# Latent attention on eight cores: eight input tiles, inputs asked for first, a smaller fill, and projections in halves

### What is the reference?

```python
x = x + attn_a(layernorm(x), ...)      # 16 heads, latent rank 256, causal, 8 x 4096 x 1024
x = x + ffn(layernorm(x), ...)         # rank 256, 4096 hidden
x = x + attn_b(layernorm(x), ...)      # window of 256
x = x + ffn(layernorm(x), ...)

def attn_a(x, W_DQ, W_UQ, W_QR, W_DKV, W_UK, W_UV, W_KR, W_O):
    c_q  = x @ W_DQ;   Qc = c_q @ W_UQ;  Qr = rope(c_q @ W_QR)
    c_kv = x @ W_DKV;  Kc = c_kv @ W_UK; V = c_kv @ W_UV
    Kr = rope(x @ W_KR)                # one for all heads
    scores = clip([Qc, Qr] @ [Kc, Kr].T, -80, 80)
    weights = softmax(causal(scores) / sqrt(96))
    return (weights @ V) @ W_O
```

### What was edited?

In the latent part SyncE asks for the first four input tiles before the small constants, the input tiles become eight, and the copies of the rotated keys go into the queue three chunks later. GpSimd loads the up-weights after the first four tiles' statistics, and fills only the middle third of each value buffer: the first buffer at the start, the second when all tiles are normalised. ScalarE no longer waits for the fills; TensorE waits for them ahead of the attention. In the attention each side projection is split into two halves (for keys and queries the two halves of the sum over the latent rank, for values the two row tiles), and the halves are spread over the pair's steps at even distances, from step 4 on.

```diff
 def pair_sides(NC, p):
...
-    spots = [(c, 3) for c in range(NC)] * 2
-    more = [(c, u) for c in range(1, NC) for u in range(6, 4 * c + 4, 2)]
-    n = len(todo) - len(spots)
-    spots += [more[(2 * i + 1) * len(more) // (2 * n)] for i in range(n)]
+    units = sum(4 * c + 4 for c in range(NC)) - 8
     sides = {}
-    for spot, unit in zip(sorted(spots), todo):
-        sides.setdefault(spot, []).append(unit)
+    for i, unit in enumerate(todo):
+        for half in range(2):
+            sides.setdefault(4 + (2 * i + half) * units // (2 * len(todo)), []).append(unit + (half,))
     return sides
...
         def sync_program(e):
-            for name, dst in smalls:
-                e.dma_start(out=dst[:], in_=DT[name]).then_inc(sem["const_ld"], 16)
             def load_x(i):
-                if i >= 4:
-                    e.wait_ge(sem["xn"], i - 3)
-                e.dma_start(out=xa[i % 4][:], in_=xv[i]).then_inc(sem["xa_ld%d" % (i % 4)], 16)
+                if i >= 8:
+                    e.wait_ge(sem["xn"], i - 7)
+                e.dma_start(out=xa[i % 8][:], in_=xv[i]).then_inc(sem["xa_ld%d" % (i % 8)], 16)
...
+            for c in range(NC):
+                for t in range(4):
+                    load_x(4 * c + t)
+                if c == 0:
+                    for name, dst in smalls:
+                        e.dma_start(out=dst[:], in_=DT[name]).then_inc(sem["const_ld"], 16)
+                load_tab(c)
+                if c >= 3:
+                    copy_part(c - 3)
+            for c in range(max(0, NC - 3), NC):
+                copy_part(c)
...
-                    for kind, cc, i in SIDES[p].get((c, u), []):
+                    for kind, cc, i, half in SIDES[p].get(g % GP, []):
                         b = 6 + side % 2
-                        side += 1
-                        take(b)
+                        side += half
+                        if half == 0:
+                            take(b)
                         if kind == "K":
-                            keys(b, p + 1, cc).then_inc(sem["k_ps"], 1)
-                            drained[b] = ("k_sb", p * NC + cc + 1)
+                            ins = keys(b, p + 1, cc, (half,))
+                            if half:
+                                ins.then_inc(sem["k_ps"], 1)
+                                drained[b] = ("k_sb", p * NC + cc + 1)
...
             for w in ("wdkv", "wdq", "wkr"):
                 weights(w, "w_lat")
-            for w in ("wuk", "wuq", "wuv"):
-                weights(w, "w_up")
+            def ones(b):
+                e.memset(VB[b][:].rearrange("p (m x j) -> p m x j", m=64, x=3)[:, :, 1, :], 1.0
+                         ).then_inc(sem["ones_set"], 1)
+            ones(0)
+            e.wait_ge(sem["ones_set"], 1)
             e.wait_ge(sem["const_ld"], 16 * len(smalls))
             for t in range(4):
                 spread(t)
-            for b in range(2):
-                e.memset(VB[b][:], 1.0).then_inc(sem["ones_set"], 1)
+            for w in ("wuk", "wuq", "wuv"):
+                weights(w, "w_up")
...
+                    e.wait_ge(sem["kr_sb"], c + 1)
+            e.wait_ge(sem["xn"], nt)
+            ones(1)
+            e.wait_ge(sem["ones_set"], 2)
```

More of the change, by code:

```diff
@@ L273, in build @@
         assert _[0] <= mid + 32768 + 6 * 2048 + 8192
+        put, _ = lay(late)
+        xa += [put("xa%d" % i, D, F32) for i in range(4, 8)]
         put, posB = lay()
@@ L318, in build @@
         sems("ln_st", "ln_mv", "ln_ve", "ln_rstd", "xn", "t_ps", "xnT_a", "xnT_d")
-        sems("xa_ld0", "xa_ld1", "xa_ld2", "xa_ld3", "xnT0", "w_lat", "w_up")
+        sems(*["xa_ld%d" % i for i in range(8)], "xnT0", "w_lat", "w_up")
         for c in range(NC):
@@ L388, in load_tab, with copy_part @@
                 e.dma_start(out=tab[:, cs], in_=DT["tab"][:, cs]).then_inc(sem["tab_ld%d" % c], 16)
[L390 to L397, removed]
+            def copy_part(c):
                 cs = slice(c * 512, c * 512 + 512)
@@ L524, in tensor_program, with keys @@
             e.wait_ge(sem["const_ld"], 16 * len(smalls))
-            def keys(b, p, c):
-                for k in range(2):
+            def keys(b, p, c, ks=(0, 1)):
+                for k in ks:
                     ins = e.matmul(bank(b), W["wuk"][:, k * 1024 + p * 128:k * 1024 + p * 128 + 128],
@@ L530, in keys, with queries @@
                 return ins
-            def queries(b, hd, c):
-                for k in range(2):
+            def queries(b, hd, c, ks=(0, 1)):
+                for k in ks:
                     ins = e.matmul(bank(b), W["wuq"][:, k * 2048 + hd * 128:k * 2048 + hd * 128 + 128],
@@ L537, in queries, with vals @@
                 return ins
-            def vals(b, q, c, hf):
-                for t in range(2):
+            def vals(b, q, c, hf, ts=(0, 1)):
+                for t in ts:
                     for k in range(2):
@@ L614, in tensor_program @@
                     ins.then_inc(sem["sc_ps"], 1)
-                    for kind, cc, i in SIDES[p].get((c, u), []):
+                    for kind, cc, i, half in SIDES[p].get(g % GP, []):
                         b = 6 + side % 2
-                        side += 1
-                        take(b)
+                        side += half
+                        if half == 0:
+                            take(b)
                         if kind == "K":
-                            keys(b, p + 1, cc).then_inc(sem["k_ps"], 1)
-                            drained[b] = ("k_sb", p * NC + cc + 1)
+                            ins = keys(b, p + 1, cc, (half,))
+                            if half:
+                                ins.then_inc(sem["k_ps"], 1)
+                                drained[b] = ("k_sb", p * NC + cc + 1)
                         elif kind == "Q":
-                            queries(b, 2 * (p + 1) + i, cc).then_inc(sem["q_ps"], 1)
-                            drained[b] = ("q_sb", 2 * (p * NC + cc) + i + 1)
-                        else:
-                            vals(b, (p + 1) // 2, cc, i).then_inc(sem["v_ps"], 1)
-                            drained[b] = ("v_sb", 2 * (p // 2 * NC + cc) + i + 1)
+                            ins = queries(b, 2 * (p + 1) + i, cc, (half,))
+                            if half:
+                                ins.then_inc(sem["q_ps"], 1)
+                                drained[b] = ("q_sb", 2 * (p * NC + cc) + i + 1)
+                        else:
+                            ins = vals(b, (p + 1) // 2, cc, i, (half,))
+                            if half:
+                                ins.then_inc(sem["v_ps"], 1)
+                                drained[b] = ("v_sb", 2 * (p // 2 * NC + cc) + i + 1)
                 if g >= LAG:
@@ L865, in turned @@
                        in_=bankbf(b).rearrange("p (k j) -> p k j", k=8)).then_inc(sem["xnT_a"], 1)
-            e.wait_ge(sem["ones_set"], 2)
             for g, (kind, c, i) in enumerate(FIRST):
@@ L1060, in vector_program @@
                     L = c * 4 + 4 + i
-                    e.wait_ge(sem["xa_ld%d" % (L % 4)], 16 * (L // 4 + 1))
-                    moments(L, xa[L % 4])
+                    e.wait_ge(sem["xa_ld%d" % (L % 8)], 16 * (L // 8 + 1))
+                    moments(L, xa[L % 8])
                     if i:
-                        normalise(L - 1, xa[(L - 1) % 4])
+                        normalise(L - 1, xa[(L - 1) % 8])
                 elif kind == "KR":
                     if c + 1 < NC:
-                        normalise(c * 4 + 7, xa[3])
+                        normalise(c * 4 + 7, xa[(c * 4 + 7) % 8])
                     cs = slice(c * 512, c * 512 + 512)
@@ L1085, in vector_program @@
                     p, c, u, nk = A2U[g]
-                    for kind, cc, i in SIDES[p].get((c, u), []):
+                    for kind, cc, i, half in SIDES[p].get(g % GP, []):
                         b = 6 + side % 2
-                        side += 1
+                        side += half
+                        if half == 0:
+                            continue
                         if kind == "K":
```

### Where does the old version spend its time?

How to read it: one execution, slowest core, us unless ns; L and a number is a source line. 1 busy time by engine, 2 the same in 40 slices (tenths; PEclk the granted TensorE clock), 3 DMA queues, 4 the chain that set the end, 5 groups by cost and what they waited for, 6 DMA issues and landing times.

```text
span 3176.5 us, 52313 instructions; the slowest of 8 cores (3162.0 to 3176.5 us)
## 1 busy us (share of the span) xinstructions
PE 2814.8 (89%) x14752; PEld 1220.7 (38%) x14752; DVE 1804.7 (57%) x3648; ACT 2021.8 (64%) x2564; POOL 762.6 (24%) x1035
## 2 busy tenths in 40 slices
PE   1778898989898989887999977999999998599999
PEld 0433333333333333333444433444444443244444
DVE  4556677666766676654544533566666655244543
ACT  0459999999899999994445442455555554145455
POOL 4221111111111110202312220223323322344431
PEclk9889999999999999998999997999999996599999
DMA  5320000000000000441423231111111101303231
GB/s 111 125 80 8 8 8 7 9 8 8 8 8 8 8 8 8 75 112 44 88 106 126 80 116 40 31 39 33 31 40 33 33 11 39 119 21 120 87 118 75
DMA packets 73423, 161.77 MB, mean 51 GB/s; under 512 B 8640, under 2 KB 42304, under 8 KB 73024
## 3 DMA queue, kind: packets, MB, share of 16 engines
q1 hardware_dynamic: 67392, 138.50, 12.6%
q0 software_dynamic: 5760, 19.93, 3.8%
HBM read 126.02 MB, written 50.33 MB: 56 GB/s over the span
## 4 chain that ended last, share of the span: by engine, by line
PE 77%; DVE 7%; ACT 7%; issue 4%; DMA 2%; POOL 2%; SPq 1%; DVEq 0%; ACTq 0%; POOLq 0%
PE psum L612 15%; PE psum L642 13%; PE psum L663 7%; PE psum L696 7%; PE psum L686 7%; ACT pt L902 6%; PE psum L763 4%; PE psum L744 3%; PE psum L828 3%; PE psum L753 2%; PE psum L789 2%; PE psum L785 2%; PE psum L675 2%; PE psum L807 2%; DMA xa<-x 2%
## 5 line engine op out<-in xcount | busy, mean ns | idle before, releaser
L902 ACT ACTIVATE pt<-psum 128x1024 bf16<-128x1024 f32 (+3 forms) x1152 | 1033.1, 949 | 79.3 <-PE psum L612 75.5
L612 PE MATMUL psum<-QB,KB 128*128 128x512 bf16 (+3 forms) x2304 | 645.3, 361 | 110.9 <-ACT pt L902 102.5
L642 PE MATMUL psum<-pt,VB 128*128 128x512 bf16 (+3 forms) x2304 | 644.3, 361 | 27.3 <-DVE accs L1121 13.5
L1106 DVE TENSOR_SCALAR pt<-pt 128x1024 bf16<-128x1024 bf16 x896 | 437.6, 497 | 343.1 <-ACT pt L902 341.6
L940 ACT ACTIVATE hid<-psum,b_s 128x512 bf16<-128x512 f32 x512 | 350.2, 688 | 341.7 <-PE psum L686 336.3
L1325 POOL TENSOR_TENSOR atn<-accs,lnd 64x512 bf16<-64x512 f32 x128 | 169.9, 1327 | 1071.2 <-ACT lnd L915 1047.1
L1216 DVE TENSOR_REDUCE mx<-psum 128x1 f32<-128x384 f32 (+2 forms) x512 | 255.1, 540 | 233.4 <-PE psum L789 214.7
L612 PEld LDWEIGHTS psum<-QB,KB 128*128 128x128 bf16 x2304 | 176.7, 96 | 474.4 <-issue 390.2
L642 PEld LDWEIGHTS psum<-pt,VB 128*128 128x128 bf16 x2304 | 214.4, 97 | 282.7 <-issue 68.3
L1006 ACT ACTIVATE pc<-psum 128x1024 bf16<-128x1024 f32 (+2 forms) x192 | 190.4, 992 | 202.5 <-PE psum L811 202.5
L686 PE MATMUL psum<-pl,W_v 128*128 128x512 bf16 x1024 | 304.2, 379 | 1.9 <-DVE pl L1155 1.9
(11 more groups left out here) (116 smaller groups left out, 3702.2 us busy)
## 6 DMA issues: line engine op xcount, KB each, us to landing
xa<-x SPq DMA_DIRECT2D x32, 512.0 KB, 5.6
att<-aD SPq DMA_DIRECT2D x16, 1024.0 KB, 6.5
xr<-x SPq DMA_DIRECT2D x32, 512.0 KB, 7.2
x2D<-xr SPq DMA_DIRECT2D x32, 512.0 KB, 2.7
xc<-x2D SPq DMA_DIRECT2D x32, 512.0 KB, 3.7
xr<-x2D SPq DMA_DIRECT2D x32, 512.0 KB, 7.0
out<-xr SPq DMA_DIRECT2D x32, 512.0 KB, 2.7
aD<-atn SPq DMA_DIRECT2D x64, 128.0 KB, 1.9
```

Source lines behind the costliest of these rows:

```text
L612: ins = e.matmul(bank((g % 2) * 2 + h, o, 512), KB[s][h][:, u * 128:u * 128 + 128], QB[s][h][:, c * 512 + o:c * 512 + 512], start=True, st ...
L642: ins = e.matmul(bank(4 + h, o, 512), VB[p // 2 % 2][:, vo + h * 64:vo + h * 64 + 128], pt[(g - LAG) % 6][:, h * 512 + o:h * 512 + 512], s ...
L902: e.activation(out=pt[g % 6][:].rearrange("p (h j) -> p h j", h=2)[:, :, o:512], in_=psum[:, (g % 2) * 1024:(g % 2) * 1024 + 1024] .rearra ...
L1106: e.tensor_scalar(out=pg, in0=pg, scalar1=P_HI, scalar2=P_LO, op0=ALU.min, op1=ALU.max).then_inc(sem["pt_rdy"], 1)
```

### What were the times without the change?

| | |
|---|---|
| Three timed runs | 3177.14, 3306.37 and 3349.0 us |
| Profiled execution | 3178.08 us, span of its slowest core 3176.5 us |
| Busy over the span | TensorE 2814.8, ScalarE 2021.8, VectorE 1804.7, GpSimd 762.6 us |
| 140 to 180 us (latent part) | TensorE busy 30.80 of 40 us at granted clock 0.88; VectorE 23.87; DMA 124 GB/s |
| 260 to 1420 us (attention) | ScalarE busy 1077.34 of 1160 us, TensorE 1035.80 at granted clock 1.00, VectorE 780.73 |

### What did the forecast say?

ScalarE was taken to set the attention's pace, with waits for fills and inputs in the latent part. 22 + 20 - 2 + 20 = 60 us off 3177.14 gives about 3117 us, range 3080 to 3155 us.

### Faster or slower?

The kernel now needs 1.2% less time.

The changed kernel took 3139.72 us in the median of four runs (3126.53 to 3141.71). Runs in which the cores of a die ran at a lower clock are left out here and in all that follows. Against the kernel before, the ratio is 0.9875, 95% interval 0.9829 to 0.9921: 1.25% faster, some 37 to 40 us. The profiled execution was the shortest of the four: 3126.53 us against 3178.08 before, 51.6 us less. In the other three some cores showed a granted clock of 0.955 to 0.958, the others 0.959 to 0.968, and the core that ended last was one of the former.

What follows compares the result with a forecast made beforehand.

Steps and rivals of the forecast that it cites:

- the start: Start of the latent part: smaller fill saves about 20 us, earlier inputs some 4, later up-weights cost a few; net 22.
- the chunks: Latent part, 66 to 245 us: eight input tiles and earlier loads nearly end VectorE's input wait, saving about 20 us.
- the attention: Attention stage: evenly spaced projection halves cut ScalarE's 64.2 us wait for scores by a third, about 20 us.
- The second fill: Near the end of the latent part: the second value buffer's fill, moved there, may cost 2 us.
- The floor: Latent chunks: TensorE busy 30.80 of 40 us, so a chunk of about 19.6 us can't fall much under 16.5.
- The strongest way to no gain: Halves double the attention's score wait (+60 us), bandwidth-limited inputs save only 20 us: about 3215 us; no chance of its own.

### Why was the prediction right and wrong?

The forecast was 60 us less than 3177 us: 22 for the start, 20 for the chunks, 20 for the attention, 2 taken off. The profiled execution gave 51.6 us, the median of the timed runs 37. The direction was right. Inside the sum the start was right, the chunks were priced too low, and the attention's 20 us did not come. That last error is the larger one; 9 us more than forecast from the chunks hid a part of it.

**The main cause of the outcome** is the latent part, which ends 50.0 us earlier (first score at 167.6 us, not 217.6), while the attention kept its length (1238.4 us, before 1238.7). With the side projections put back whole at their old steps and only the latent part changed, the kernel took 3125.4 us against some 3177 us: all of the gain. Of the 50 us, 21 come from the start and 29 from six chunks; the second fill took 1 back.

- **The start: right in size.** The prediction took 20 us for the fill on GpSimd that held VectorE up, 4 us for the earlier start, and a few back for the late up-weights, net 22. The first latent projection started 30.8 us earlier, and the first key projection then waited 9.7 us for the up-weights: 21 us net. The parts were larger on both sides, so some luck is in the net. The new fills alone, in the kernel before, gave 22 us (3154 to 3156 us). The mechanism was right but not the whole of it. The prediction let ScalarE wait behind VectorE; but ScalarE also waited for the fills by itself, until 64.13 us, beside VectorE's normalisation that ended at 64.54 us. Both changes were made together, so how the 22 us divide is not shown. The Trainium skill, "SBUF — State Buffer", section "Who interferes with whom", says that VectorE and GpSimd share a pair of ports, which the instruction that is issued first keeps for its whole length, and names `tensor_scalar` among the operations that can need it. The trace agrees that it was held: the `tensor_scalar` issued 0.15 us behind the first fill took 21.00 us and outlasted both fills (20.61 us together), and its like took 0.94 us in the changed kernel. No other VectorE instruction was issued beside a fill, so the trace doesn't show which others would be held.
- **The chunks: right cause, too small.** The prediction gave them 20 us, since TensorE was busy 30.80 of 40 us at a clock of 0.88, and set a floor of 16.5 us a chunk. They follow each other at 14.5 us in the changed kernel ((158.56 - 71.40) / 6), 19.4 us before ((209.35 - 92.75) / 6): 29 us over the six. The floor was wrong: it took busy time at a lowered clock for work. With the waits gone the granted clock was 1.00 in every window from 78 to 152 us. The same products kept TensorE busy 15.2 us a chunk before and 12.75 us after, 2.4 of the 4.9 us. With four input tiles and loads one chunk ahead, all else as changed, the chunks took 19.1 us again, the clock fell to 0.82 to 0.91, and the first score came 22 to 24 us later. The Trainium skill, "TensorE: Matmul & The Clock Gate", Part 1, says that the lower clock, 1.2 GHz, is the resting state and that activity lifts it to 2.4 GHz. That agrees with the chunk shown: the eight products of 128 columns (they turn an input tile) right behind a wait of 1.9 us still took 0.61 us, as they do without waits, but the next eight, behind a second wait of 1.7 us, took 1.01 us, and two products of 512 columns after them 1.06 us, where they take 0.59 us without the waits.
- **The second fill: 2 us forecast.** TensorE waited 5.0 us for it ahead of the first score. The stretch from the last rotation projection to the first score grew by only 0.9 us (8.21 to 9.09), since there had been a wait of 4.2 us for the key copies.
- **The attention: this step failed.** The prediction was that halves at even distances would make each push of the next score small enough for ScalarE's slack, and so take away a third of its 64 us of waiting for scores, 20 us. The attention's length stayed, 1238.7 us before and 1238.4 after. ScalarE's wait did fall, from 75.5 to 62.7 us over the whole stage. But the busy time of its exponentials rose from 1033.1 to 1041.7 us. A single one took no longer (1020 and 1021 ns for 128x1024), so successive ones overlap less in the trace, which points to delays too short to show as waits.
  The step also didn't ask what the old places had been good for. Two whole projections stood at the fourth step of each chunk, where the first value product must wait for VectorE's 1.23 us copy of the accumulators. At even distances a single half at most stands there (in three of eight chunks of one pair, in six of the next), and TensorE's wait for the copy rose from 13.5 to 45.5 us. Four combinations show two effects apart: whole projections at old steps 1236 us, whole at even distances 1252 us, halves at even distances 1237 us, halves (of those not at the fourth step) at old steps 1227 us. So halving gains 10 to 15 us, and the even distances give 10 to 16 us back.
  The copy's wait itself is not what costs. In none of the four does ScalarE idle before the fourth to sixth exponential of a chunk, where a late value product would show. The even distances add their idle time before the first two exponentials: 53 us against 41 with halves, 50 against 39 with whole projections. The fourth step was a place where TensorE had time to spare; part of its work now stands where ScalarE is already waiting. No run moved only the work of the fourth step, so how the loss divides between it and the other steps stays open.
- **The strongest way to no gain** was that halves would double ScalarE's waits while bandwidth held the inputs back. Neither came. DMA moved 165 GB/s in a chunk of the changed kernel, 129 before.
- **What stays open.** Three of the four timed runs took 13 to 15 us more than the profiled one, in cores with a slightly lower clock, and no trace shows where. In the kernel with whole projections at old steps, four runs lay within 2 us. Whole projections at even distances had two runs near 3140 us and two at 3153 us. Whether the spread has to do with the even distances is not settled: the kernel with four input tiles has them too, and its four runs lay within 2 us.

### What carries over to other kernels?

Before a piece of work is moved off its fixed place, look at whether the engine that sets the pace has work in hand there. Work at such a place costs little, even if it fills its own engine; the same work where the pace-setting engine already waits adds to the wait. Here the plan that kept two whole projections at the place with slack, and halved only the others, was the fastest (1227 us of attention). A wait that grows on another engine is a loss only if the pace-setting engine waits behind it. A stage whose clock reads below 1.00 and that has waits in it can hold two gains, the waits and the clock, so its busy time is no floor. And put a long fill on GpSimd where VectorE has nothing to do and no engine waits for it.

### What did the runs show that was not expected?

- The granted clock of the chunks rose from between 0.82 and 0.91 to 1.00 when the waits for inputs went, and fell back when they were put back. Over six chunks with the same 518 products it is worth 2.4 us of TensorE's busy time a chunk (15.2 to 12.75 us), about half of what a chunk became shorter; the rest were waits.
- Two fills of 128x12288 took 20.61 us, one of 128x4096 in runs of 64 elements 3.55 us. That is about a third of 10.3 us, so the gaps cost nothing to speak of.
- With only two banks for the side projections, a third that comes within a few steps waits for VectorE. Four halves at one step made 67 us of such waits where whole projections had next to none. ScalarE then idled 23 us before the fifth exponential of the chunks, where it had not idled at all, and the attention grew by 20 us.
